# Attention scores moved from their own tile's slot into the next tile's slot, with the order of four engines and the use of the PSUM banks rearranged

**Trace summary.** How to read it: one execution, slowest core, us unless ns; L and a number is a source line. 1 busy time by engine, 2 the same in 40 slices (tenths; PEclk the granted TensorE clock), 3 DMA queues, 4 the chain that set the end, 5 groups by cost and what they waited for, 6 DMA issues and landing times.

```text
span 556.4 us, 11511 instructions; the slowest of 8 cores (551.5 to 556.4 us)
## 1 busy us (share of the span) xinstructions
PE 512.2 (92%) x4015; PEld 364.8 (66%) x4015; DVE 389.2 (70%) x880; ACT 316.5 (57%) x688; POOL 291.2 (52%) x438
## 2 busy tenths in 40 slices
PE   8699999999779999999999999999999999989886
PEld 5356765766557667667676676676766766767566
DVE  3344556658577788687787887887877878768734
ACT  2444655454444666657656666565575665655653
POOL 2421433225485574864846846657448566383510
PEclk9889999999898999999999999999999999899999
DMA  8940000020000200032001120030200300000000
GB/s 225 223 150 2 2 1 2 11 67 2 0 1 1 68 11 1 1 114 77 1 2 48 67 78 2 0 110 6 77 2 1 114 3 0 2 1 1 5 1 10
DMA packets 15291, 20.72 MB, mean 37 GB/s; under 512 B 1408, under 2 KB 11908, under 8 KB 14468
## 3 DMA queue, kind: packets, MB, share of 16 engines
q1 hardware_dynamic: 15236, 20.00, 12.0%
HBM read 19.82 MB, written 0.18 MB: 36 GB/s over the span
## 4 chain that ended last, share of the span: by engine, by line
PE 33%; POOL 27%; DVE 20%; issue 11%; ACT 3%; SPq 2%; DMA 1%; DVEq 0%; POOLq 0%
POOL T L416 10%; POOL T L409 10%; DVE NML L1120 4%; PE bank L566 4%; PE bank L673 4%; DVE RSL L1128 4%; DVE T L1097 4%; PE bank L651 3%; PE bank L758 3%; PE bank L718 3%; PE bank L575 3%; ACT PR L922 3%; PE bank L590 2%; DVE SS L1104 2%; DVE T L1096 2%
## 5 line engine op out<-in xcount | busy, mean ns | idle before, releaser
L409 POOL TENSOR_TENSOR T<-T 128x512 f32<-128x512 f32 x72 | 91.9, 1276 | 22.4 <-DVE T L1097 20.9
L440 POOL TENSOR_TENSOR PL<-PL,RIL 128x512 f32<-128x512 f32 x36 | 37.5, 1043 | 115.4 <-DVE RIL L1131 115.4
L416 POOL TENSOR_TENSOR T<-T,RN 128x512 f32<-128x512 f32 x72 | 74.9, 1052 | 6.5
L701 PEld LDWEIGHTS bank<-YS,WU 128*128 128x128 f32 x576 | 69.6, 192 | 7.7 <-issue 7.7
L701 PE MATMUL bank<-YS,WU 128*128 128x128 f32 (+1 forms) x576 | 72.2, 274 | 0.0
L651 PE MATMUL bank<-ident,T 128*128 128x128 f32 x288 | 45.7, 289 | 26.0 <-POOL T L416 18.7
L468 POOL TENSOR_SCALAR PR<-PR,RI 128x512 f32<-128x512 f32 x48 | 32.6, 692 | 66.5 <-DVE RI L1212 66.3
L631 PE MATMUL bank<-WQK,ZA 128*128 128x512 f32 x144 | 66.7, 605 | 0.0
L651 PEld LDWEIGHTS bank<-ident,T 128*128 128x128 f32 x288 | 31.3, 144 | 46.9 <-POOL T L416 25.2
L692 PE MATMUL bank<-PT,XK 64*128 64x512 f32 x132 | 59.6, 641 | 0.0
L922 ACT ACTIVATE PR<-PR,NM 128x512 f32<-128x512 f32 x48 | 34.3, 715 | 43.3 <-DVE NM L1237 43.3
(11 more groups left out here) (117 smaller groups left out, 962.9 us busy)
## 6 DMA issues: line engine op xcount, KB each, us to landing
WQK<-wqk_dram SPq DMA_DIRECT2D x6, 1024.0 KB, 6.7
WVT<-wvt_dram SPq DMA_DIRECT2D x6, 512.0 KB, 5.1
WO<-wo_dram SPq DMA_DIRECT2D x6, 512.0 KB, 6.5
W1S<-w_dram SPq DMA_DIRECT2D x6, 341.0 KB, 7.5
MASK<-mask_dram SPq DMA_DIRECT2D x3, 256.0 KB, 10.7
W2S<-w_dram SPq DMA_DIRECT2D x6, 114.0 KB
WR<-attn_Wr_dram SPq DMA_DIRECT2D x1, 512.0 KB, 11.8
W<-attn_Wk_dram SPq DMA_DIRECT2D x1, 384.0 KB, 5.9
```

Of the source, the lines that this page charges most:

```text
L409: pool.tensor_tensor(t1, t1, t2[:, :, ::-1, :], ALU.add).then_inc(s_rot.sem, 1)
L416: pool.tensor_tensor(t1, t1, r, ALU.mult).then_inc(s_scaled.sem, 1)
L701: m = pe.matmul(MISC[:, part(t, Y)], WU[l % 2][:, h, :], YS[:, h, part(t)], start=h == 0, stop=h == HEADS - 1)
```

**Starting point.**

| | us |
|---|---|
| median of 3 runs | 559.73 |
| range | 559.27 to 637.16 |
| the profiled execution | 558.66 |
| its span, slowest core | 556.4 |
| spans of its eight cores | 551.5 to 556.4 |
| TensorE matmul busy | 512.2 (92%) |
| VectorE busy | 389.2 (70%) |
| ScalarE busy | 316.5 (57%) |
| GpSimd busy | 291.2 (52%) |
| mean DMA rate | 37 GB/s |

**Computes.**

```
x = x + attention(layernorm(x), Wq, Wk, Wv, Wr)          # x: (4, 512, 128), 16 heads of 64, causal
z = layernorm(x)
for i in range(6):
    z = attn_layer(shift_tokens(z), Wqkv[i], q_scale[i], k_scale[i], Wo[i]) + z
    z = ffn_layer(shift_tokens(z), ln_g[i], ln_b[i], W1[i], b1[i], W2[i], b2[i]) + z
x = x + z

# attn_layer: q, k l2-normed, scaled, rotated by tables; windows of 32 queries over 64 keys
out = local_attention(q, k, v); return out @ Wo
# ffn_layer: layernorm, then (a * gelu(gate)) @ W2 + b2 with a, gate = split(xn @ W1 + b1)
```

**Change tried.** Scores of tile k - 1 are now issued in slot k, behind `front(k, 0)`, `front(k, 1)` and `attn_out(k - 2)`, which is no longer split. `front(k, 2)` and `front(k, 3)` come behind them, since they write the banks of the scores, with `turn_x` and the two feed-forward norm products between. The transposes of the probabilities come behind `turn_qk(k, 0..1)`, and the four `heads` stand together. VectorE and ScalarE begin the slot with the squares, products and norms of k and take the softmax in the middle. GpSimd finishes k, then the probabilities, then q. The banks of the transposes and of the heads are given out anew, and waits follow them.

```diff
--- before.py
+++ after.py
@@ -294,7 +294,7 @@
         TURN = bank[4:7]
         MISC = bank[7]
 
-        P_TURN, HEAD, QK_TURN = TURN[0:2], (TURN[2], *TURN), (*TURN, TURN[0])
+        P_TURN, HEAD, QK_TURN = (TURN[2], TURN[0]), (TURN[1], TURN[2], TURN[0], SCORE[1]), (*TURN, TURN[0])
         Y, CENTRED, VAR, SPARE = CHUNK = [slice(i * P, (i + 1) * P) for i in range(4)]
 
         def here(g):
@@ -484,23 +484,22 @@
 
 
                 for k in SLOTS:
-                    if here(k - 1):
-                        normalise(k - 1, 0)
                     if here(k):
                         rotate(k, 0)
-                    if here(k - 1):
-                        normalise(k - 1, 1)
-                    if here(k):
+                        rotate(k, 1)
                         clamp(k, 0)
-                        rotate(k, 1)
                         inverse_norms(k, 0)
                         scale(k, 0)
                         scale(k, 1)
+                    if here(k - 1):
+                        normalise(k - 1, 0)
+                        normalise(k - 1, 1)
+                    if here(k):
+                        rotate(k, 2)
                         clamp(k, 1)
-                        rotate(k, 2)
+                        rotate(k, 3)
                         inverse_norms(k, 1)
                         scale(k, 2)
-                        rotate(k, 3)
                         scale(k, 3)
                     if here(k) and k % TILES == 1 and k // TILES + 1 < DEPTH:
                         fold_scales(k // TILES + 1)
@@ -643,9 +642,9 @@
                         pe.wait_ge(d_res.sem, d_res.at(STEPS - 1 if c == 2 else 0))
                         pe.wait_ge(d_kept0.sem, d_kept0.at(STEPS - 1))
                         pe.wait_ge(d_kept1.sem, d_kept1.at(STEPS - 1))
-                    elif c < 3:
-                        pe.wait_ge(s_hkept.sem, s_hkept.at(g - 1, c + 1))
-                    if c == 3:
+                    elif c > 1:
+                        pe.wait_ge(s_hkept.sem, s_hkept.at(g - 1, c - 1))
+                    if g == 0 and c == 3:
                         pe.wait_ge(s_kkept.sem, s_kkept.at(g, 0))
                     for i in range(4):
                         m = pe.transpose(QK_TURN[c][:, i * P:(i + 1) * P], T1[:, c, i * P:(i + 1) * P], ident[:, :])
@@ -675,6 +674,8 @@
 
                 def turn_probs(g, a):
                     pe.wait_ge(s_normed.sem, s_normed.at(g, a))
+                    if a == 1 and here(g + 1):
+                        pe.wait_ge(s_kkept.sem, s_kkept.at(g + 1, 0))
                     for i in range(4):
                         m = pe.transpose(P_TURN[a][:, i * P:(i + 1) * P], PL[:, a, i * P:(i + 1) * P], ident[:, :])
                     m.then_inc(s_pturned.sem, 1)
@@ -686,8 +687,10 @@
                         pe.wait_ge(s_pkept.sem, s_pkept.at(g))
                         for kept in s_xkept:
                             pe.wait_ge(kept.sem, kept.at(g))
-                    if i == 3 and 0 in turns(g):
-                        pe.wait_ge(s_hkept.sem, s_hkept.at(g, 0))
+                        if here(g + 1):
+                            pe.wait_ge(s_kkept.sem, s_kkept.at(g + 1))
+                    if i == 3 and here(g + 1):
+                        pe.wait_ge(s_prod.sem, s_prod.at(g + 1, 3))
                     r = rows(wl)
                     pe.matmul(HEAD[i][:, :], XK[g % 2][r, 1 - wp, :], PT[r, :, wp * DH:(wp + 1) * DH], start=True, stop=True).then_inc(s_heads.sem, turns_done(g, i))
 
@@ -713,6 +716,8 @@
                         k = (l - 1) * TILES + 1 + q // 2
                         pe.wait_ge(s_prod.sem, s_prod.at(k, 2 + q % 2))
                         pe.wait_ge(s_vokept.sem, s_vokept.at(l, q - 2))
+                        if q % 2:
+                            pe.wait_ge(s_hkept.sem, s_hkept.at(k - 1))
                     for i in range(4):
                         pr = 4 * (q // 2) + i
                         m = pe.matmul(vo_bank(l, q)[:, i * P:(i + 1) * P], WVT[rows(q % 2), pr, :], WO[rows(q % 2), pr, :], start=True, stop=True)
@@ -814,56 +819,44 @@
                     if g == STEPS + 1:
                         turn_qk(0, 2)
                         turn_qk(0, 3)
-                        scores(0, 0)
-                        scores(0, 1)
 
 
                 for k in SLOTS:
                     if here(k):
-                        for c in range(4):
-                            front(k, c)
-                    if k == TOTAL:
-                        attn_out(k - 2, last=9)
-                    elif here(k - 2) and k < TOTAL:
-                        attn_out(k - 2, last=1)
+                        front(k, 0)
+                        front(k, 1)
+                    if here(k - 2) and k <= TOTAL:
+                        attn_out(k - 2)
                     if here(k - 1):
-                        turn_probs(k - 1, 0)
-                    if here(k - 2) and k < TOTAL:
-                        attn_out(k - 2, first=2, last=9)
+                        scores(k - 1, 0)
+                        scores(k - 1, 1)
                     if k == 1:
-                        keep_clock(10, HEAD[0])
-                    if here(k - 1):
-                        turn_probs(k - 1, 1)
-                    if here(k - 2) and k <= TOTAL:
-                        attn_out(k - 2, first=10)
-                    if k == 1:
-                        keep_clock(6, HEAD[0])
+                        keep_clock(10, MISC)
                     if here(k):
                         turn_x(k, 0)
                         turn_x(k, 1)
-                    for i in turns(k - 1)[:1]:
-                        heads(k - 1, i)
+                        front(k, 2)
                     if here(k - 2):
                         ffn_centre(k - 2)
-                    for i in turns(k - 1)[1:2]:
-                        heads(k - 1, i)
+                    if here(k):
+                        front(k, 3)
                     if here(k - 2):
                         ffn_var(k - 2)
                     if k == 1:
                         norm_var(TILES - 1)
-                    for i in turns(k - 1)[2:]:
-                        heads(k - 1, i)
                     if here(k):
                         turn_qk(k, 0)
                         turn_qk(k, 1)
+                    if here(k - 1):
+                        turn_probs(k - 1, 0)
+                        turn_probs(k - 1, 1)
                     l, parts = vo_parts(k)
-
-                    for q in parts if k == 1 else parts[:1]:
+                    for q in parts[:1]:
                         vo(l, q)
                     if here(k) and k % TILES == 0:
                         fold_bias(k // TILES)
-                    if here(k):
-                        turn_qk(k, 2)
+                    for i in turns(k - 1):
+                        heads(k - 1, i)
                     if k >= TOTAL:
                         keep_clock(8 if k == TOTAL else 12, SCORE[0])
                     if here(k - 2):
@@ -871,15 +864,14 @@
                         ffn_up(k - 2, 1)
                     if k == TOTAL:
                         attn_out(k - 1)
-                    for q in () if k == 1 else parts[1:]:
-                        vo(l, q)
-                    if here(k):
-                        turn_qk(k, 3)
+                    if here(k):
+                        turn_qk(k, 2)
                     if here(k - 2):
                         ffn_down(k - 2)
-                    if here(k):
-                        scores(k, 0)
-                        scores(k, 1)
+                    for q in parts[1:]:
+                        vo(l, q)
+                    if here(k):
+                        turn_qk(k, 3)
 
             @block.scalar
             def _(act):
@@ -1013,45 +1005,44 @@
 
 
                 for k in SLOTS:
+                    if here(k):
+                        square(k, 0)
+                        square(k, 1)
+                        guess_norms(k, 0)
                     if here(k - 1):
                         exp(k - 1, 0)
                     if here(k):
-                        square(k, 0)
+                        keep_x(k)
+                        square(k, 2)
                     if here(k - 1):
                         exp(k - 1, 1)
-                    if here(k):
-                        square(k, 1)
-                        square(k, 2)
-                        square(k, 3)
-                    if here(k - 1):
-                        keep_probs(k - 1, 0)
-                    if here(k):
-                        guess_norms(k, 0)
-                    if here(k - 1):
-                        keep_probs(k - 1, 1)
-                    if here(k):
-                        keep_x(k)
-                    for i in turns(k - 1)[:1]:
-                        keep_heads(k - 1, i)
                     if here(k - 2):
                         ffn_square(k - 2)
                     if here(k):
```

(81 more changed lines are left out.)

**Outcome.**

| | before | changed |
|---|---|---|
| median of 4 runs, us | 559.96 | 582.93 |
| range, us | 559.27 to 637.16 | 581.83 to 583.68 |
| spans of the eight cores, profiled execution | 551.5 to 556.4 | 575.3 to 581.8 |
| mean granted TensorE clock by core | 0.978 to 0.991 | 0.951 to 0.960 |

The account below looks back on a forecast made before the run. A slot is as long as its loop of waits, from first projection to q's last transpose: 22.5 us plus 0.6 to 1.7, so 23.8. 1.65 us more over 16 slots is 26, plus 2 for the last softmax: 588 us (564 to 606).

Parts of the forecast that it names:

- a new loop: From a slot's first projection to the last transpose of q, ahead of the next slot's first projection: a slot of 23.8 us.
- up to the first product: Slot's front: the first square waits for the table load, so VectorE's products begin about 2.7 us into the slot.
- rotation to scaling: Behind VectorE's last products: rotation, inverse norms and two scalings, put at 4.53 us as in the kernel before.
- feed-forward and folded weights: Slot's end: heads, up projections, gelu, down projection and part of the folded weights delay the last transpose, 0.6 to 1.7 us.
- VectorE's stretch: VectorE's work through the last products, now with the feed-forward's inverse deviation and value copy: 14.8 us.
- The table load: ScalarE's 1.28 us load, starting 0.65 us after the last transpose, formerly hidden behind the scores; now the first square waits.
- the last tile's softmax: At the kernel's end: this softmax, now uncovered, adds 2 us.
- The strongest way to the other side: VectorE gets ahead, scores leave the path, TensorE closes 1 us of gaps a slot: 543 us; faster had chance 0.10.

**Why the prediction was right, what of it was luck, and where its steps missed.**

The main cause, stated outright: a slot is as long as a loop through the last transpose of q, VectorE's work and GpSimd's scalings, and the change's new order of the other work put more into that loop than moving the scores took out. Between the last transpose and VectorE's first work of the next slot down projection and scores went out (2.15 us) and projection, table load and first square came in (2.80 us); 0.31 us more came in behind VectorE's last products, and a slot took 0.83 us more at full clock. Over 16 slots that is 13 of the 23 us; the rest goes in the main with a lower granted clock and with the start and the end of the kernel. With the scores kept in the next tile's slot and the banks kept as changed, three reorderings around them (the scores ahead of the attention output; ScalarE's load of the table for exp and ln ahead of its copies of q; the last products of q ahead of the feed-forward's inverse deviation, with gelu's table earlier) brought the kernel from 582.93 to 553.05 us, below the 559.73 us of before. At full clock a layer of three slots went from 68.95 to 63.87 us; before the change it was 66.45. The same reorderings were not tried on the kernel before.

- **The loop is longer than before.** The prediction forecast 588 us (564 to 606) from a new loop: first projection, products, rotation and scaling of q, last transpose, next projection. The trace closes that loop to 23.13 us, with 2.80 us up to the first product (2.7 forecast), 4.54 us for rotation to scaling (4.53 forecast) and 1.37 us of feed-forward and folded weights ahead of the last transpose (0.6 to 1.7 forecast). These steps held: where they put the loop is where the trace has it.
- **VectorE's stretch was mis-sized.** This is the term that missed. It was put at 14.8 us: 14.1 us as before, less 0.9 us of gaps, plus 1.6 us for the feed-forward's inverse deviation and the value copy. In the trace of before VectorE is busy for 12.58 of those 14.11 us, so the gaps were 1.53 us; in the changed kernel it is busy for 13.32 us, 0.74 more (0.85 more than in a slot of the same kind before) and not 1.6, and idle for 0.52. The stretch measured 13.84 us. So a slot averages 22.98 us at full clock and not 23.8, and the order of work costs 0.83 us a slot and not 1.65.
- **The table load is in the loop, but not alone.** The prediction said that the load, no longer hidden behind the scores, held up the loop, and that the scores were out of it. With the load alone put ahead of the copies of q the products began 1.05 us earlier, and VectorE then waited 0.77 us for the scores: 0.12 us a slot, and 583.50 us for the kernel. Two projections, the attention output and the scores are one piece of work in TensorE's order, which ends 6.7 us into the slot, only 0.2 us before VectorE is ready. The scores had not left the path; a second branch of nearly the same length stood beside them. Only shortening both gave 0.74 us a slot.
- **That 588 came so near to 582.93 is luck.** Sixteen slots at 0.83 us are 13 us, and the forecast had 26. Of the rest of the measured 23 us only 2 us at the end have a term in it. The 13 us alone would give 573 us, slower and inside the range; that 588 us came within 5 us of the result they do not explain. Core 7 is 21.0 us longer. Of these, 3.05 lie up to the end of slot 1, where the granted clock was 0.80 in place of 0.99, and 1.17 in slot 2. The twelve slots behind it are 12.65 us longer, 10.0 of it at full clock, and one of them alone lost 1.92 us at a mean clock of 0.86. The last slots and the end add 4.13, a part of it where the last tile's softmax is no longer covered. The prediction gave that 2 us, and the slot that holds it took 19.72 us in place of 17.66, a 2.06 us that also has a lower clock in it (0.83 against 1.00). The two are not told apart there, and why the clock is lower in the changed kernel stays open.
- **The strongest way to the other side** was that the scores leave the path and TensorE closes its gaps, at 543 us. The changed order does not do it, but the kernel with all three reorderings, at 553.05 us, goes 6.7 of those 16.7 us below the kernel before. That the scores' new place is itself a gain, given the other new orders, is shown by putting them alone back at the end of their own slot: 619.69 us, 1.93 us more a slot.

The table load took 1.28 us, the mean in every trace. By the Trainium skill, page "ScalarE: Activation LUTs", section "What ACT_TABLE_LOAD costs", a load takes about 1283 ns, and the traces agree; the same section adds about 1380 ns of drain for every switch, and here the measurement decides against it: the load began 0.02 us after the copy of q ended (379.49 to 379.51) and the next square began 0.02 us after the load (380.79 to 380.81).

**What to carry to other kernels.**

Taking a piece of work out of a loop gains nothing if the order that replaces it puts another piece of the same length there: close the old and the new loop between the same points, in slots of the same kind, and compare the pieces (here 2.15 us out, 2.80 us in, between the last transpose and VectorE's first work). Look beside the wait that ends last for the one that ends just before it: here starting VectorE 1.05 us earlier was worth 0.12 us a slot alone, having the scores earlier 0.28 us alone, and both together 0.74 us. Where the granted clock moves between kernels, compare slots at the same clock first, or an order that is better looks like no gain: the kernel with both the table load and the scores moved forward takes 66.72 us a layer and 571.4 us in all, the one with only the scores moved 68.11 and 571.1 us.

**What the runs showed of the hardware that was not expected.**

With the last products put ahead of the feed-forward's inverse deviation, one small VectorE operation of it (two SBUF inputs, 128x128 or 128x96) falls under a rotation on GpSimd. The source view of its line on core 7, between 200 and 480 us, of that kernel (thirteen slots) and then of the changed kernel (twelve; columns: count, then duration in ns min/median/max):

```profile
L128 DVE TENSOR_TENSOR VEF<-RSF,VEF x13: 1261/1265/1269, 207.5 to 476.7; 128x128 f32<-128x128 f32 x9, 128x96 f32<-128x96 f32 x4
```

```profile
L128 DVE TENSOR_TENSOR VEF<-RSF,VEF x12: 257/292/293, 208.9 to 464.1; 128x128 f32<-128x128 f32 x8, 128x96 f32<-128x96 f32 x4
```

It takes 1265 ns in place of 292, every time, and in the timeline it ends 0.10 us after the rotation beside it (387.18 to 388.44, the rotation 387.07 to 388.34). So it ended with GpSimd's operation, as if it had waited for it. This agrees with the Trainium skill, page "SBUF — State Buffer", section "SBUF: two separate sides", by which VectorE and GpSimd share one pair of ports and whichever starts first holds it for its whole instruction when VectorE's has two SBUF inputs and GpSimd's reads SBUF, as both do here. In the kernel before, the operation behind it, with two SBUF inputs as well, took 1.07 us once in thirteen, from 407.21 to 408.28, beside a scaling on GpSimd from 407.09 to 408.13.

The reordering still gained 0.92 us a slot, and the trace of one slot shows why: this 1 us lies nearly all off the path. The up projection comes later by it, but the transposes of q behind the up projection waited for GpSimd's scaling all the same:

```profile
389.15 1.44 PE L763 MATMUL bank<-XNF,W1S 128*114 128x96 f32 x12 [0.41 <-DVE XNF L1145]
...
390.66 0.42 PEld L650 LDWEIGHTS bank<-ident,T 128*128 128x128 f32 x4 [0.24 <-POOL T L416]
```

Behind them 0.86 us pass from the down projection's start to that of the folded weights (391.15 to 392.01), against 0.73 us in the changed kernel, so at most 0.13 us of it reaches the last transpose there.
